# Differential attention: exps over four and two PSUM banks by turns

## What was changed

The 256 pieces are gathered in 171 units of two pieces and one piece by turns. A unit of two pieces lies in banks 0 to 3 and has one exp of 2,048 columns, a unit of one piece in banks 4 and 5 with one exp of 1,024. The scores run two units ahead. The probabilities have places for three quads, all in wide; the query rows move from wide to weights. The products and the waits count units accordingly.

```diff
--- before.py
+++ after.py
@@ -143,20 +143,26 @@
         TROWS = SHIFT_ROWS + 8 * len(PAIRS_QK)
         RING_LOADS = 16 * 2
         SCALE1 = 0.5
-        NBUF = 3
         SLOTS = HG
         QW = 2 * P
         NG = B * SG
         NU = 2 * KC
         QUADS = KC
-        PQ = 4
+        PIECES = NG * NU
+        UNITS = []
+        for first in range(0, PIECES, 3):
+            UNITS.append((first, min(2, PIECES - first)))
+            if first + 2 < PIECES:
+                UNITS.append((first + 2, 1))
+        UNIT_OF = [u for u, (first, pieces) in enumerate(UNITS) for _ in range(pieces)]
+        PQ = 3
         VCOLS = 9
         LIMIT = 64.0
 
         TWO_ONES = float(np.array([0x3F803F80], np.uint32).view(np.float32)[0])
-        probs_d = (wide[:, 0:4096], weights[:, 0:4096])
+        probs_d = wide[:, 0:6144]
         k_square = wide[:, 0:4096].bitcast(BF16)
-        q_rows = wide[:, 4096:8192].bitcast(BF16)
+        q_rows = weights[:, 0:4096].bitcast(BF16)
         q_masked = wide[:, 8192:9728].bitcast(BF16).rearrange("p (i b j c) -> p i b j c", i=3, b=B, j=2)
 
         acc_sb = wide[:, 12288:13312].rearrange("p (i c) -> p i c", i=2)
@@ -571,7 +577,8 @@
 
             for b in range(1, B):
                 for g in range(HG):
-                    sp.wait_ge(scores_mm, SG * NU * (b - 1) + NU * (g // GI) + NU - 1 + (g % GI) // 2)
+                    last = SG * NU * (b - 1) + NU * (g // GI) + NU - 2 + (g % GI) // 2
+                    sp.wait_ge(scores_mm, UNIT_OF[last] + 1)
                     load_keys(b, g, ring_loaded)
 
             sp.wait_ge(pv_done, NG * QUADS)
@@ -738,15 +745,15 @@
             act.wait_ge(q1_mm, 1)
             nc.scalar.copy(q_parts[:, 0, :], ps[:, 0, :]).then_inc(q1_part, 1)
             nc.scalar.activation(aux_t[:], ps[:, 0, :], ACT.Square).then_inc(q1_square, 1)
-            for u in range(NG * NU):
-                quad = u // 2
+            for u, (first, pieces) in enumerate(UNITS):
+                quad = (first + pieces - 1) // 2
                 act.wait_ge(scores_mm, u + 1)
-                if u % 2 == 0 and quad >= PQ:
+                if quad >= PQ:
                     act.wait_ge(pv_done, quad - PQ + 1)
-                bank = 2 * (u % NBUF)
-                at = (2 * (quad % 2) + u % 2) * 2 * BANK
-                nc.scalar.activation(probs_d[quad % PQ // 2][:, at:at + 2 * BANK],
-                                     ps[:, bank:bank + 2, :].rearrange("p k c -> p (k c)"),
+                bank = 4 * (u % 2)
+                at = first % (2 * PQ) * 2 * BANK
+                nc.scalar.activation(probs_d[:, at:at + pieces * 2 * BANK],
+                                     ps[:, bank:bank + 2 * pieces, :].rearrange("p k c -> p (k c)"),
                                      ACT.Exp, scale=SCALE1).then_inc(exp_done, 1)
 
             norm_scalar(act, 4)
@@ -1473,21 +1480,24 @@
 
             def score_unit(u):
 
-                n, c, pair = u // NU, u % NU // 2, u % 2
-                b, k = n // SG, n % SG
-                if c == 0:
-                    pe.wait_ge(q_rows_loaded[b], 16)
-                    pe.wait_ge(ring_loaded[GI * k // 2 + pair], (b + 1) * RING_LOADS)
-                if u >= NBUF:
-                    pe.wait_ge(exp_done, u - NBUF + 1)
-                for i in range(2):
-                    g = GI * k + 2 * pair + i
-                    for half in range(2):
-                        rows = slice(64 * half, 64 * half + TROWS)
-                        mm = nc.tensor.matmul(ps[:, 2 * (u % NBUF) + half, i * QW:(i + 1) * QW],
-                                              key_ring[rows, g, c * P:(c + 1) * P],
-                                              q_rows[rows, (b * HG + g) * QW:(b * HG + g + 1) * QW],
-                                              start=True, stop=True)
+                first, pieces = UNITS[u]
+                if u >= 2:
+                    pe.wait_ge(exp_done, u - 1)
+                for piece in range(first, first + pieces):
+                    n, c, pair = piece // NU, piece % NU // 2, piece % 2
+                    b, k = n // SG, n % SG
+                    if c == 0:
+                        pe.wait_ge(q_rows_loaded[b], 16)
+                        pe.wait_ge(ring_loaded[GI * k // 2 + pair], (b + 1) * RING_LOADS)
+                    for i in range(2):
+                        g = GI * k + 2 * pair + i
+                        for half in range(2):
+                            rows = slice(64 * half, 64 * half + TROWS)
+                            bank = 4 * (u % 2) + 2 * (piece - first) + half
+                            mm = nc.tensor.matmul(ps[:, bank, i * QW:(i + 1) * QW],
+                                                  key_ring[rows, g, c * P:(c + 1) * P],
+                                                  q_rows[rows, (b * HG + g) * QW:(b * HG + g + 1) * QW],
+                                                  start=True, stop=True)
                 mm.then_inc(scores_mm, 1)
 
             def weigh_quad(quad):
@@ -1496,11 +1506,11 @@
                 b, k = n // SG, n % SG
                 if c == 0 and n >= 2:
                     pe.wait_ge(folded, n - 1)
-                pe.wait_ge(exp_done, 2 * quad + 2)
+                pe.wait_ge(exp_done, UNIT_OF[2 * quad + 1] + 1)
                 for i in range(GI):
                     g = GI * k + i
-                    at = (2 * (quad % 2) + i // 2) * 2 * BANK
-                    probs = probs_d[quad % PQ // 2][:, at:at + 2 * BANK].rearrange("p (h i c) -> p h i c", h=2, i=2)
+                    at = (2 * (quad % PQ) + i // 2) * 2 * BANK
+                    probs = probs_d[:, at:at + 2 * BANK].rearrange("p (h i c) -> p h i c", h=2, i=2)
                     at_v = (KC * b + c) * VROW + VG * g
                     mm = nc.tensor.matmul(ps[32 * i:32 * (i + 1), 6 + n % 2, :].rearrange("p (h c) -> p h c", h=2),
                                           v1[:, at_v:at_v + 32], probs[:, :, i % 2, :],
@@ -1519,15 +1529,16 @@
                         start=True, stop=True)
                 mm.then_inc(fold_mm, 1)
 
-            for u in range(NBUF):
-                score_unit(u)
-            for u in range(NG * NU):
-                if u + NBUF < NG * NU:
-                    score_unit(u + NBUF)
-                if u % 2 == 1:
-                    weigh_quad(u // 2)
-                if u % NU == 3 and u > NU:
-                    fold_items(u // NU - 1)
+            score_unit(0)
+            score_unit(1)
+            for u, (first, pieces) in enumerate(UNITS):
+                if u + 2 < len(UNITS):
+                    score_unit(u + 2)
+                for piece in range(first, first + pieces):
+                    if piece % 2 == 1:
+                        weigh_quad(piece // 2)
+                    if piece % NU == 3 and piece > NU:
+                        fold_items(piece // NU - 1)
             fold_items(NG - 1)
 
 
```

## The program it belongs to

```python
def _L1_xattn_ref(encoder_feature, decoder_feature, Wq, Wk, Wv, lambda_q1, lambda_q2, lambda_k1, lambda_k2):
    ...
    q = q.reshape(b, t, 2 * HEADS, half).transpose(0, 2, 1, 3)
    k = k.reshape(b, n, 2 * HEADS, half).transpose(0, 2, 1, 3)
    v = v.reshape(b, n, HEADS, dh).transpose(0, 2, 1, 3)
    lam = jnp.exp(jnp.sum(lambda_q1 * lambda_k1)) - jnp.exp(jnp.sum(lambda_q2 * lambda_k2)) + LAMBDA_INIT
    scale = 1.0 / jnp.sqrt(jnp.float32(half))
    att = jax.nn.softmax(jnp.einsum('bhtd,bhnd->bhtn', q, k) * scale, axis=-1)
    att = att.reshape(b, HEADS, 2, t, n)
    att = att[:, :, 0] - lam * att[:, :, 1]
    out = jnp.einsum('bhtn,bhnd->bhtd', att, v)
    return out.transpose(0, 2, 1, 3).reshape(b, t, hid)
```

## The kernel as it stood

| | |
|---|---|
| median of 3 runs | 578.56 us (577.93 to 581.91) |
| profiled execution | 575.34 us, span 573.6 us |
| busy PE, ACT, DVE (share of the span) | 85%, 63%, 29% |
| exps of the differential attention (L748) | 256, first start 250.9 us, last 487.0 us |
| 290 to 325 us: busy ACT, PE | 34.93 and 33.18 us of 35 |

### Its profile

How to read it: one execution, slowest core, us unless ns; L and a number is a source line. 1 busy time by engine, 2 the same in 40 slices (tenths; PEclk the granted TensorE clock), 3 DMA queues, 4 the chain that set the end, 5 groups by cost and what they waited for, 6 DMA issues and landing times.

```text
span 573.6 us, 8619 instructions
## 1 busy us (share of the span) xinstructions
PE 487.5 (85%) x3570; PEld 223.2 (39%) x3570; DVE 169.1 (29%) x412; ACT 361.4 (63%) x566; POOL 46.9 (8%) x59
## 2 busy tenths in 40 slices
PE   5895987898767899359999999999999999868897
PEld 2563765644655457112222222222222222444336
DVE  4414245248553366500000100010001000564862
ACT  2543463324777421149999999999999999133320
POOL 5223262200000000000000000000000000000100
PEclk9998999999999999559999999999999999899899
DMA  7978685600040700282404030312112000800000
GB/s 241 323 179 232 246 295 219 227 30 1 2 142 7 293 0 1 78 238 41 147 2 147 2 131 18 108 41 85 64 61 88 1 1 1 118 0 1 1 0 20
DMA packets 36691, 54.95 MB, mean 96 GB/s; under 512 B 11436, under 2 KB 24232, under 8 KB 36136
## 3 DMA queue, kind: packets, MB, share of 16 engines
q1 hardware_dynamic: 36648, 54.35, 30.1%
HBM read 35.21 MB, written 19.14 MB: 95 GB/s over the span
## 4 chain that ended last, share of the span: by engine, by line
PE 37%; ACT 30%; issue 13%; DVE 9%; SPq 7%; DMA 3%; POOL 1%; POOLq 0%; DVEq 0%
ACT wide L748 15%; ACT weights L748 9%; PE ps L1505 3%; PE ps L1487 3%; PE ps L1593 3%; PE ps L1396 3%; PE ps L1387 2%; PE ps L458 2%; SPq L484 2%; PE ps L1271 2%; PE ps L1621 2%; SPq L489 2%; DVE work L890 2%; PE ps L1515 1%; PE ps L1338 1%
## 5 line engine op out<-in xcount | busy, mean ns | idle before, releaser
L748 ACT ACTIVATE wide<-ps 128x1024 f32<-128x1024 f32 x128 | 125.4, 1188 | 12.3 <-PE ps L1487 12.3
L748 ACT ACTIVATE weights<-ps 128x1024 f32<-128x1024 f32 x128 | 128.0, 1218 | 1.8 <-PE ps L1487 1.3
L1487 PE MATMUL ps<-wide,work 54*128 54x256 bf16 x1024 | 97.8, 279 | 20.1 <-DMA wide<-q_rep 7.5
L1487 PEld LDWEIGHTS ps<-wide,work 54*128 54x128 bf16 x1024 | 31.5, 95 | 152.4 <-ACT wide L748 77.6
L1505 PE MATMUL ps<-wide,v 128*32 128x512 f32 x512 | 69.9, 619 | 0.0
L1505 PE MATMUL ps<-weights,v 128*32 128x512 f32 x512 | 68.2, 605 | 0.9 <-ACT weights L748 0.8
L1048 DVE COPY wide<-ps 128x512 f32<-128x512 f32 x8 | 5.5, 691 | 207.1 <-PE ps L1505 207.1
L438 POOL TENSOR_TENSOR rstd<-var_eps,minus_half 128x4 f32<-128x4 f32 x8 | 8.2, 1019 | 420.5 <-DVE var_eps L417 387.0
L458 PE MATMUL ps<-ident_h 128*128 128x512 bf16 x127 | 32.3, 413 | 4.0 <-POOL ident_h L601 4.0
L449 ACT COPY xn_t<-ps 128x512 f32<-128x512 f32 x6 | 3.5, 585 | 41.2 <-PE ps L444 41.2
L703 ACT ACTIVATE work<-ps,nmax 128x128 f32<-128x128 f32 x64 | 22.4, 409 | 5.7 <-DVE nmax L884 5.7
(11 more groups left out here) (237 smaller groups left out, 623.9 us busy)
## 6 DMA issues: line engine op xcount, KB each, us to landing
work<-key_rep SPq DMA_DIRECT2D x32, 512.0 KB, 5.5
key_rep<-k_parts SPq DMA_DIRECT2D x24, 512.0 KB, 6.7
work<-in_mask_BxS_ik SPq DMA_DIRECT2D x4, 1024.0 KB, 6.9
key_rep<-weights SPq DMA_DIRECT2D x2, 1536.0 KB, 13.8
wide<-q_rep SPq DMA_DIRECT2D x4, 512.0 KB, 6.9
q_rep<-wide SPq DMA_DIRECT2D x6, 256.0 KB, 3.3
key_rep<-weights SPq DMA_DIRECT2D x1, 1024.0 KB, 16.6
wide<-in_L_ffn_w SPq DMA_DIRECT2D x1, 1024.0 KB, 5.4
```

The lines of the kernel that those rows point to most:

```text
L748: nc.scalar.activation(probs_d[quad % PQ // 2][:, at:at + 2 * BANK], ps[:, bank:bank + 2, :].rearrange("p k c -> p (k c)"), ACT.Exp, scale ...
L1487: mm = nc.tensor.matmul(ps[:, 2 * (u % NBUF) + half, i * QW:(i + 1) * QW], key_ring[rows, g, c * P:(c + 1) * P], q_rows[rows, (b * HG + g) ...
```

## On the chip

Run time stayed within half a per cent, up by 0.48%.

| | before | after |
|---|---|---|
| median of 20 runs | 577.0 us (574.53 to 581.91) | 580.02 us (578.09 to 582.47) |
| profiled execution | 575.34 us, span 573.6 | 579.58 us, span 577.8 |
| first exp starts, last exp ends | 250.86, 488.34 us | 250.71, 490.70 us |
| first exp to last | 237.48 us | 239.99 us |
| from there to the end of the span | 85.3 us | 87.1 us |

The ratio is 1.0048 (95% interval 1.003 to 1.0066): a little slower, where a little faster was forecast. In the traces 2.5 us of it lie between the first exp and the last. Behind that, executions of one and the same kernel differ by several microseconds with TensorE's granted clock, which the last experiment shows.

A forecast was written before the change was run, and what follows sets the result against it. ScalarE's exps were taken to set the pace from about 251 to 488 us. Fewer exps save at most 5.1 us; with small stalls likely, half was taken, 2.5 us off, giving 576.0 us, range 572.5 to 585.0.

The forecast's parts named there:

- The sum: TensorE's work around the four-bank refill: load, eight score matmuls, and in every second turn two quads, about 4.7 of 5.4 us.
- the short exp: ScalarE's exp of two banks, 1,024 columns, 0.92 us, during which the four-bank refill must finish.
- the largest gain: One 2,048- and one 1,024-column exp take 2.69 us in place of 2.75; over 85 turns at most 5.1 us.
- The fixed cost of one exp: Fixed part of an exp's step on ScalarE, from copies of 512 and 128 columns: 0.06 us.
- The refill fits into the short exp: Refilling four banks on TensorE takes 0.86 to 0.9 us against 0.92 us of ScalarE's two-bank exp; it just fits.
- two quads ahead of it: In every second turn two probabilities-times-values quads, 1.06 us each, precede the four-bank refill; stall up to 0.1 us, 42 places.
- The steady gain: Time saved over the exp stretch by fewer, larger exps after likely stalls, taken as half of at most 5.1: 2.5 us.
- Three quads of probabilities: Places for three chunks of probabilities were claimed to hold long enough; no cost was put on them.
- The path to the other side: Four-bank refill misses the two-bank exp by 0.1 us every turn, 0.3 behind two quads: 17 us lost, about 590; slower 0.23.
- the ring of refills and quads: TensorE's refills and quads between ScalarE's exps: about 4.7 us of work in 5.4, stall up to 0.1 us in 42 places.

The follow-up runs named there:

- the last experiment: The changed kernel with all folds moved behind one-piece units that complete no quad, run again unchanged for a second trace: 579.0 us, ratio 1.0024.

## Afterwards

### Why the prediction was wrong

The forecast was 576.0 us, about 0.4% below the 578.56 us known then; measured were 580.02 against 577.0 us, 0.48% slower. The time fell within the range, 572.5 to 585.0, but by luck: its upper part stood for another mechanism, told below, and the change went the other way.

**The main cause.** At the edge of each group of 32 pieces stands a fold, four float32 matmuls that take the group's sums apart by head, 1.0 us of TensorE. With three score buffers most of it hid behind exps whose scores were ready; with two buffers it stands on the path. In the kernel after, 1.0 us of fold stands between a quad's product and the refill, the score matmuls that ScalarE waits for next. A turn of six pieces (two exps of four banks and two of two) that holds a fold takes 6.46 us in place of 5.44 at five of seven edges, and 0.50 us is lost at each of the other two, 5 x 1.02 + 2 x 0.50 = 6.1 us in all. Leaving the seven folds out took 6.96 us from the stretch between the first exp and the last in the kernel after (239.99 to 233.03), 6.1 of it at the edges and some 0.9 in the start, where TensorE's clock rose earlier in that execution; in the kernel before it took 1.25 us (237.48 to 236.23). The whole kernel took 574.65 us in the median with the change and without folds, and 577.1 without both.

**The step that failed.** The sum listed the refill, the short exp and the two quads, and took half of the largest gain, 2.5 us. It put at nothing, without a reason, what TensorE does once per group and not in every turn: the fold, which cost 6.1 us after the change. The row stood in the trace before as well (L1515 is the fold there):

```profile
281.34 4.09 ACT L748 ACTIVATE wide<-ps 128x1024 f32<-128x1024 f32 x4
284.96 4.32 ACT L748 ACTIVATE weights<-ps 128x1024 f32<-128x1024 f32 x4
...
286.80 1.08 PE L1515 MATMUL ps<-small_w,wide 128*128 128x36 f32 x8
```

The four exps beside it end at 284.96 + 4.32 = 289.28 us, 3.85 behind the four ahead of them (281.34 + 4.09 = 285.43), in place of 3.67; but only the steady turn was read.

**What held.**
- The fixed cost of one exp. It was put at 0.06 us from copies of two widths, with one exp fewer per three pieces. With the folds left out and the products cut to half their columns, so that only ScalarE sets the pace, six pieces took 5.37 us where TensorE's clock held, as 2 x 2.69 had it, against 5.50 before. The saving is 0.13 us a turn.
- The refill fits into the short exp, and two quads ahead of it stall ScalarE by up to 0.1 us in every second refill. Measured: 5.44 us with all columns, 5.37 with half, so 0.07 us a turn. A chain runs through the turn: exp of four banks, refill, quad, refill, quad, refill, exp.
- The steady gain, (5.50 - 5.44) x some 42 turns = 2.5 us, is what the forecast took off. That the two agree to a tenth is luck, since half of the largest gain was a choice and not worked out.
- Three quads of probabilities are enough: in the kernel after, every recorded wait of ScalarE within the stage was for scores, none for a product.

The account of the stretch from first to last exp: 2.5 us gained in the turns, 6.1 lost at the edges where 1.25 was lost before, which makes 2.4 us more; the traces of before and after differ by 2.51, and in both the clock was still at 0.50 from 256 to 258 us, so that their starts compare.

**The path to the other side.** The prediction's way to a slower time was a refill that misses the short exp by 0.1 us in every turn and by 0.3 behind two quads, 590 us. It doesn't: with the folds gone, ScalarE ran 168 exps in 227.73 us without one recorded wait, and the ring of refills and quads cost no more than the 0.07 us a turn.

**The place, not the amount.** With all folds kept but moved to where TensorE pauses 0.65 us in a turn, behind a unit that completes no quad, an edge cost 0.30 us and the stretch from the first exp to the last fell from 239.99 to 235.18 and 236.1 us in two traces. The kernel's time didn't follow, 579.25 and 579.0 us in two series: in a long execution that was traced, the part behind the attention took 89.0 us instead of 84.6, with a granted clock of 0.51 from 510 to 520 us where a short one had 1.00. At one mean clock, 0.967, the kernel with moved folds took 573.15 and 574.31 us, the kernel before 574.02 to 575.41 (four executions) and the changed kernel 578.09 and 578.10. So the changed kernel's loss of 3 us is not a clock that fell oftener: its median clock was 0.9625, that of the kernel before 0.964 and 0.961 in two later series. Why the clock fell oftener with the folds moved (0.953) stays open.

### What to carry to other kernels

When a buffer is taken away for larger instructions, the sum must hold not the steady turn alone but every piece of work that the filling engine does now and then, at the place in its order where it stands: most of what a third buffer hid is lost with two, here 6.1 of 7 us against 1.25 before. Look for the pause that the tight order leaves, and put the occasional work there: 1.0 us of folds cost 0.30 in the pause and 1.0 in front of the refill. Ahead of any of that, the gain of fewer, larger instructions can be had from two widths of the same engine; here it was 0.06 us for each of 85 exps saved, 5 us at most, less than the 6.1 us lost at the edges between groups.

### What was not expected of the hardware

- Products in four column groups of the array take as long as in two: 1.00 and 0.98 us for 512 columns of float32, while four with half the columns took 0.57. The Trainium skill, "TensorE: Matmul & The Clock Gate", section "The mechanism", has matmuls in different tiles of the array run at once, their starts a few nanoseconds apart; the trace agrees, 0.02 us for two more.
- One and the same kernel, the one with moved folds, took 571.3 and 577.6 us of span in two traces, and 4.4 us of the difference lie behind the attention, where TensorE's clock fell in one and not in the other. A little behind a wait of 2.91 us, eight 128-column matmuls took 2.05 us in the long execution; in the short one, behind 2.90 us, they took 1.13. A microsecond saved ahead of such a part can be lost in the total's median.
- With less work TensorE had the lower clock within the attention: 0.91 from 340 to 400 us with half the columns of the products, 43.51 us busy, and 1.00 with all of them, 52.81 us busy in the same stretch (one trace each, both without folds).
